# Routed tokens of a mixture of experts as full tiles of 256 and blocks of 128, in place of padded tiles of 256

**Profile.** How to read it: one execution, slowest core, us unless ns; L and a number is a source line. 1 busy time by engine, 2 the same in 40 slices (tenths; PEclk the granted TensorE clock), 3 DMA queues, 4 the chain that set the end, 5 groups by cost and what they waited for, 6 DMA issues and landing times. The chain is left out here.

```text
span 1361.1 us, 29482 instructions
## 1 busy us (share of the span) xinstructions
PE 1137.2 (84%) x8900; PEld 903.5 (66%) x8901; DVE 1025.4 (75%) x1803; ACT 666.2 (49%) x1798; POOL 634.2 (47%) x688
## 2 busy tenths in 40 slices
PE   6688878887217999999999999995888898977777
PEld 4466666674116988888988888792666666654333
DVE  4899999979794555555555555367999999977997
ACT  2587777765722232332322332344555555545665
POOL 4666656647732111111122111137888888754540
PEclk9799999997657999999999999998999999988999
DMA  4240000007302211111111121221110111000001
GB/s 160 97 152 1 0 1 0 1 1 249 123 0 81 81 49 46 46 53 48 46 46 50 48 48 47 89 59 31 33 32 24 31 32 32 16 1 1 32 31 62
DMA packets 51179, 67.34 MB, mean 49 GB/s; under 512 B 6708, under 2 KB 41648, under 8 KB 50993
## 3 DMA queue, kind: packets, MB, share of 16 engines
q1 hardware_dynamic: 44209, 47.69, 10.8%
q0 software_dynamic: 6912, 18.88, 5.1%
HBM read 47.95 MB, written 18.61 MB: 49 GB/s over the span
## 5 line engine op out<-in xcount | busy, mean ns | idle before, releaser
L1285 ACT ACTIVATE work<-banks,b_cols 128x256 f32<-128x256 f32 x312 | 131.0, 471 | 299.7 <-PE banks L1223 299.7
L563 ACT ACTIVATE work<-banks,nmax 128x77 f32<-128x77 f32 x1024 | 229.0, 391 | 2.3 <-DVE nmax L475 2.2
L1223 PE MATMUL banks<-work,region_a 128*128 128x256 f16 x1872 | 225.6, 274 | 0.9 <-DVE work L1296 0.9
L1238 PE MATMUL banks<-region_b,work 128*128 x1872 | 223.3, 273 | 0.0
L678 PE MATMUL banks<-region_b,work 128*128 128x256 f16 x1920 | 221.2, 273 | 1.9 <-DVE x_res L512 1.9
L678 PEld LDWEIGHTS banks<-region_b,work 128*128 128x128 f16 x1920 | 188.4, 98 | 24.3 <-DVE work L502 1.5
L1223 PEld LDWEIGHTS banks<-work,region_a 128*128 x1872 | 183.9, 98 | 23.8 <-issue 1.2
L1238 PEld LDWEIGHTS banks<-region_b,work 128*128 128x128 f16 x1872 | 181.5, 98 | 20.3
L1303 DVE CAST work<-work 128x512 f16<-128x512 f32 x156 | 66.3, 425 | 151.4 <-ACT work L1285 151.4
L571 ACT ACTIVATE work<-banks 128x1280 f16<-128x1280 f32 x64 | 79.3, 1239 | 179.2 <-PE banks L660 178.9
L1190 POOL COPY idx_ring<-slot_token 128x2 int32 (+1 forms) x41 | 7.5, 184 | 333.6 <-PE banks L1212 307.0
(11 more groups left out here) (219 smaller groups left out, 1811.7 us busy)
## 6 DMA issues: line engine op xcount, KB each, us to landing
ys<-work SPq DMA_DIRECT2D x39, 256.0 KB, 2.1
region_a<-in_L_ffn_W SPq DMA_DIRECT2D x31, 256.0 KB, 2.9
region_b<-in_L_ffn_W SPq DMA_DIRECT2D x7, 1024.0 KB, 8.3
x_res<-in_x SPq DMA_DIRECT2D x4, 1024.0 KB, 11.2
xs<-region_b SPq DMA_DIRECT2D x8, 512.0 KB, 3.7
out<-x_res SPq DMA_DIRECT2D x8, 512.0 KB, 2.9
wkv_early<-in_L_xattn_w_kv SPq DMA_DIRECT2D x6, 256.0 KB, 3.4
work<-xs,idx_ring POOLq DMA_INDIRECT x80, 2.8
```

Of the source, the lines that this page charges most:

```text
L563: nc.scalar.activation(S[:, par, h * SK:(h + 1) * SK], pS[:, b, at:at + SK], ACT.Exp, bias=nmax[:, par, h:h + 1], scale=softmax_scale).the ...
L1223: last = nc.tensor.matmul(banks[:, b, (f % 2) * TT:(f % 2) * TT + TT], wA[:, bass.ds(e, 1), o:o + P].rearrange("p a m -> p (a m)"), xgT[:, ...
L1238: last = nc.tensor.matmul(pY[:, s, :], hh[:, b, ph, k, s * P:(s + 1) * P], wB[:, bass.ds(e, 1), o:o + D].rearrange("p a m -> p (a m)"), st ...
L1285: nc.scalar.activation(hf[:, b % 2, k * TT:(k + 1) * TT], banks[:, b, k * TT:(k + 1) * TT], ACT.Gelu, bias=b1f[:, bass.ds(e * FC + (2 * b ...
```

**Starting point.**

- median of 3 runs: 1364.75 us (1362.62 to 1366.09)
- span of the profiled execution: 1361.1 us
- PE (TensorE matmul) busy: 1137.2 us, 84%
- DVE (VectorE) busy: 1025.4 us, 75%
- ACT (ScalarE) busy: 666.2 us, 49%
- POOL (GpSimd) busy: 634.2 us, 47%
- up-projection matmuls of the experts, L1223: 1872, 225.6 us busy
- down-projection matmuls, L1238: 1872, 223.3 us busy

**Reference program.**

```python
def _L0_ffn_ref(x, Wg, bg, W1, b1, W2, b2):
    D_MODEL, D_FF, NUM_EXPERTS, TOP_K = 256, 1024, 8, 2
    gate_logits = jnp.einsum('bsd,de->bse', x, Wg) + bg
    gate_probs = jax.nn.softmax(gate_logits, axis=-1)
    topk_probs, topk_idx = jax.lax.top_k(gate_probs, TOP_K)
    topk_probs = topk_probs / jnp.sum(topk_probs, axis=-1, keepdims=True)
    onehot = jax.nn.one_hot(topk_idx, NUM_EXPERTS, dtype=x.dtype)
    weights = jnp.einsum('bske,bsk->bse', onehot, topk_probs)
    h = jax.nn.gelu(jnp.einsum('bsd,edf->bsef', x, W1) + b1, approximate=False)
    y = jnp.einsum('bsef,efd->bsed', h, W2) + b2
    return jnp.einsum('bsed,bse->bsd', y, weights)

x = x + tanh(g_xattn[0]) * _L0_xattn_ref(_layernorm(x), ctx_1024, ...)
x = x + tanh(g_ffn[0])   * _L0_ffn_ref(_layernorm(x), ...)
x = x + tanh(g_xattn[1]) * _L1_xattn_ref(_layernorm(x), ctx_1024, ...)
x = x + tanh(g_ffn[1])   * _L1_ffn_ref(_layernorm(x), ...)
```

**Modification.** Routing now gives each expert `count // 256` full tiles, of which the first 25 in all are used as such. What is left of each expert's tokens goes into blocks of 128; 21 blocks hold every possible rest. In all 9088 slots stand in place of 9984. The expert stage runs the 25 tiles as before and then the 21 blocks in a pipeline of their own: a block uses two banks for its hidden layer (blocks alternate between banks 0, 1 and 2, 3), four GELUs of 128 columns for each bank, one gather of 128 rows, and one of two output buffers. A block's up-projection has 48 matmuls of 128 columns, its down-projection 24 of 256. The routing arithmetic on VectorE is longer, and semaphores of attention 0 are freed by GpSimd at the end of the expert stage for reuse.

```diff
-    NT = 2 * B * SQ // TT + E - 1
-    NH = 2 * (NT + 2)
+    NF = 2 * B * SQ // TT - (E - 1)
+    NR = (2 * B * SQ - NF * TT + E * (P - 1)) // P
+    NT = NF + NR
+    NS = 2 * NF + NR
+    NH = NS + NS % 2
...
+        held = {}
+
         def sem(name):
-            return ctx.enter_context(nc.semaphore(name))
+            held[name] = nc.alloc_semaphore(name=name)
+            return held[name]
+
+        def clear_of(prefix):
+
+            names = [name for name in held if name.startswith(prefix)]
+            nc.clear_and_free_semaphores([held.pop(name) for name in names])
...
                         link(nc.vector.tensor_tensor_scan(incl[:, e, :], ones_t, pTot[:, :, e], 0.0, ALU.mult, ALU.add))
-                    link(nc.vector.tensor_scalar(tiles_i[:, 0, :], incl[:, :, T - 1], float(TT - 1), None, ALU.add))
+                    count_e = incl[:, :, T - 1]
+                    link(nc.vector.tensor_copy(tiles_i[:, 0, :], count_e))
                     link(nc.vector.tensor_scalar(tiles_i[:, 1, :], tiles_i[:, 0, :], TT.bit_length() - 1, None, ALU.arith_shift_right))
-                    link(nc.vector.tensor_copy(tiles_f[:, 0, :], tiles_i[:, 1, :]))
-                    link(nc.vector.tensor_tensor_scan(tiles_f[:, 1, :], ones_t[:, 0:E], tiles_f[:, 0, :], 0.0, ALU.mult, ALU.add))
-                    link(nc.vector.tensor_tensor(tiles_f[:, 2, :], tiles_f[:, 1, :], tiles_f[:, 0, :], ALU.subtract))
-                    link(nc.vector.tensor_scalar(tiles_f[:, 2, :], tiles_f[:, 2, :], float(TT), None, ALU.mult))
+                    link(nc.vector.tensor_copy(full_n, tiles_i[:, 1, :]))
+                    link(nc.vector.tensor_tensor_scan(full_to, ones_t[:, 0:E], full_n, 0.0, ALU.mult, ALU.add))
+                    link(nc.vector.tensor_tensor(before_full, full_to, full_n, ALU.subtract))
+                    link(nc.vector.tensor_scalar(full_used, full_to, float(NF), None, ALU.min))
+                    link(nc.vector.tensor_scalar(full_from, before_full, float(NF), None, ALU.min))
+                    link(nc.vector.tensor_tensor(used, full_used, full_from, ALU.subtract))
+                    link(nc.vector.tensor_scalar(limit, used, float(TT), None, ALU.mult))
+                    link(nc.vector.tensor_tensor(left, count_e, limit, ALU.subtract))
+                    link(nc.vector.tensor_scalar(tiles_i[:, 2, :], left, float(P - 1), None, ALU.add))
+                    link(nc.vector.tensor_scalar(tiles_i[:, 3, :], tiles_i[:, 2, :], P.bit_length() - 1, None, ALU.arith_shift_right))
+                    link(nc.vector.tensor_copy(half_n, tiles_i[:, 3, :]))
+                    link(nc.vector.tensor_tensor_scan(half_to, ones_t[:, 0:E], half_n, 0.0, ALU.mult, ALU.add))
+                    link(nc.vector.tensor_scalar(base, full_from, float(TT), None, ALU.mult))
+                    link(nc.vector.tensor_tensor(shift, half_to, half_n, ALU.subtract))
+                    link(nc.vector.tensor_scalar(shift, shift, float(P), float(NF * TT), ALU.mult, ALU.add))
+                    link(nc.vector.tensor_tensor(shift, shift, base, ALU.subtract))
+                    link(nc.vector.tensor_tensor(shift, shift, limit, ALU.subtract))
                     link(nc.vector.tensor_tensor(tmp, incl.rearrange("p e t -> p t e"), pTot, ALU.subtract))
                     link(nc.vector.tensor_tensor(tmp, tmp, pPre, ALU.add))
-                    link(nc.vector.tensor_tensor(tmp, tmp, be(tiles_f[:, 2, :]), ALU.add))
+                    link(nc.vector.tensor_tensor(logits, tmp, be(limit), ALU.is_ge))
+                    link(nc.vector.tensor_tensor(logits, logits, be(shift), ALU.mult))
+                    link(nc.vector.tensor_tensor(tmp, tmp, be(base), ALU.add))
+                    link(nc.vector.tensor_tensor(tmp, tmp, logits, ALU.add))
...
-                    row = [1, NT, E]
-                    link(nc.vector.tensor_tensor(tile_cmp[0:1], iota_tile[0:1].unsqueeze(2).to_broadcast(row),
-                                                 tiles_f[0:1, 1, :].unsqueeze(1).to_broadcast(row), ALU.is_ge))
+                    for lo, hi, ends in ((0, NF, full_used), (NF, NT, half_to)):
+                        row = [1, hi - lo, E]
+                        link(nc.vector.tensor_tensor(tile_cmp[0:1, lo:hi], iota_tile[0:1, lo:hi].unsqueeze(2).to_broadcast(row),
+                                                     ends[0:1].unsqueeze(1).to_broadcast(row), ALU.is_ge))
...
+        pYh = [banks[:, 4, 0:D], banks[:, 6, 0:D]]
+        ys_t = ys.rearrange("(i p) d -> p i d", p=P)
+        ysb_h = [ysb[:, 0, :], ysb[:, 1, :]]
+        hh4 = hh.rearrange("p b s k (q n) -> p b s (k q) n", q=2)
+        BANKS_F, GELUS_F = 4 * NF, 2 * FC * NF // 2
...
+            def odd_even(eng, step, last_step):
+
+                with eng.Fori(0, (NR - 3) // 2) as i:
+                    step(2 * i + 1, 1, i)
+                    step(2 * i + 2, 0, i + 1)
+                step(NR - 2, 1, (NR - 2) // 2)
+                last_step(NR - 1, 0, (NR - 1) // 2)
...
+                    def write_half(h, par, pair):
+                        sp.wait_ge(s_ye, h + (NF + 1))
+                        sp.dma_start(ys_t[:, bass.ds(h + 2 * NF, 1), :].rearrange("p a d -> p (a d)"), ysb_h[par]).then_inc(s_ywh[par], 16)
...
+                    def half(h, par, pair):
+                        if isinstance(h, int) and h == 0:
+                            pool.wait_ge(s_gt2, NF)
+                        else:
+                            pool.wait_ge(s_gt2, h + (NF - 1))
+                        nc.gpsimd.tensor_copy(idx_ring[:, par, par:par + 1], slot_token[:, bass.ds(h + 2 * NF, 1)]).then_inc(s_gi, 1)
+                        pool.wait_ge(s_gi, h + (NF + 1))
+                        nc.gpsimd.tensor_tensor(small[:, 40:41], eps, eps, ALU.add)
+                        rows_of(h, par, par)
                     index(0, 0)
-                    pairs(pool, NT + 1, step)
+                    pairs(pool, NF - 1, step)
+                    wait(pool, s_gt2, NF - 1)
+                    pool.wait_ge(s_gi, NF)
                     for s in range(2):
-                        pool.wait_ge(s_xg[s], 16 * (NT + 1))
+                        rows_of(NF - 1, 0, s)
+                    half(0, 0, 0)
+                    odd_even(pool, half, half)
+                    for s in range(2):
+                        pool.wait_ge(s_xg[s], 16 * (NF + (NR + 1 - s) // 2))
+                    clear_of("xattn0_")
...
+                    def transposes_half(h, par, pair):
+                        if isinstance(h, int) and h == 0:
+                            pe.wait_ge(s_gx, NF)
+                        else:
+                            pe.wait_ge(s_gx, h + (NF - 1))
+                        pe.wait_ge(s_xg[par], 16 * pair + 16 * (NF + 1))
+                        for part in range(2):
+                            for c in range(C):
+                                last = nc.tensor.transpose(pXg[:, part, c, par * P:(par + 1) * P],
+                                                           xg[:, par, part * D + c * P:part * D + (c + 1) * P], ident16[:])
+                        last.then_inc(s_gt2, 1)
...
+                    def up_half(h, par, e, j):
+                        if isinstance(h, int) and h < 2:
+                            pe.wait_ge(s_ge, 2 * (bank_at(h, j) - 3))
+                        else:
+                            pe.wait_ge(s_ge, FC * h + (GELUS_F - 2 * FC + 4 * j + 4))
+                        for q in range(4):
+                            n = 0
+                            for pw, px in ((0, 0), (0, 1), (1, 0)):
+                                for c in range(C):
+                                    o = (2 * c + j) * 2 * Q1 + pw * Q1 + q * P
+                                    last = nc.tensor.matmul(
+                                        banks[:, 2 * par + j, q * P:(q + 1) * P],
+                                        wA[:, bass.ds(e, 1), o:o + P].rearrange("p a m -> p (a m)"),
+                                        xgT[:, px, c, par * P:(par + 1) * P], start=(n == 0), stop=(n == 3 * C - 1))
                                     n += 1
                         last.then_inc(s_up, 1)
...
+                    def down_half(h, par, e, j):
+                        pe.wait_ge(s_lo, 2 * h + (BANKS_F + j + 1))
+                        if j == 0:
+                            if isinstance(h, int) and h == 0:
+                                pe.wait_ge(s_ye, NF)
+                            else:
+                                pe.wait_ge(s_ye, h + (NF - 1))
+                        n = 0
+                        for ph, pw in ((0, 0), (1, 0), (0, 1)):
+                            for q in range(4):
+                                o = j * 2 * Q2 + pw * Q2 + q * D
+                                last = nc.tensor.matmul(
+                                    pYh[par], hh4[:, 2 * par + j, ph, q, :],
```

(159 more changed lines are left out.)

8 lines of the change are left out of this document (4 added, 4 removed).

**Estimate beforehand.** The prediction took TensorE's matmul time to bound the expert stage: -31 us there, +1.5 us for the wait at the end and +4 us for routing, about -25 us, giving 1339 us, range 1330 to 1354 us.

**Effect.** The edit cost 1.7% of the run time.

The changed kernel takes 1385.91 us (1381.53 to 1389.06, 4 runs) where the kernel before takes 1363.68 us on the same chip: a ratio of 1.0166, 95% interval 1.0149 to 1.0184. It is slower by 1.7%. The profiled execution spans 1379.8 us (1361.1 before).

A forecast was written before the change was run, and what follows sets the result against it.

The forecast's parts named there:

- That TensorE bounds the expert stage, and 39 tiles take 426 us: Expert stage before the change: TensorE has no gap, a 256 tile passes in 10.92 us; 25 remaining tiles take 273 us.
- That a block costs 5.8 us by its matmuls, and 21 blocks 122 us: Expert stage blocks: 52 matmuls at 62 ns plus 24 at 107 ns; the stage falls from 426 to 395 us, -31 us.
- That the chain from the up-projection through four GELUs and the split stays hidden: Blocks' hidden banks: about 3.0 us of other matmuls cover the wait, except at the very end, +1.5 us.
- That the routing adds 4 us: VectorE routing before the first tile: 13 more small operations, three of 128x256, less one-hot work; +4 us net.
- The way to the other side: TensorE blocks: register-addressed matmuls start no faster than 107 ns; block 8.0 us, 21 blocks 168 us, kernel about 1385 us; slower 0.08.

**Why the prediction was wrong.**

**The main cause.** The kernel became 22 us slower because in the blocks TensorE waits for its own sequencer. Weights are addressed by the expert's number, which is known only on the chip, so 48 register instructions for each block work out addresses between its 72 up- and down-projection matmuls, and loads of the number, indices and a branch for every two blocks come on top. A block has 5.5 us of matmuls to hide them and takes 8.2 us. In the up-projection one address instruction and the next are 124 ns apart on the sequencer, where a matmul of 128 columns takes 58 ns. With expert 0 written into TensorE's program of the blocks, so that the address instructions and the loads of the number go and the matmuls stay the same, the kernel took 1334.1 us where the changed kernel takes 1385.9 us and the kernel before 1363.7 us; with the loads of the number kept it took 1338.0 us. A tile of 256 has as many such instructions, and its 10.9 us of matmuls hide them all: with expert 0 written into all 39 tiles the kernel before took 1365.5 us against 1362.7 us as it stood, and its tile still 10.93 us.

**That TensorE bounds the expert stage, and 39 tiles take 426 us:** right. The 25 tiles left took 273.1 us, as forecast.

**That a block costs 5.8 us by its matmuls, and 21 blocks 122 us:** this is the step that failed. It added up the array's time (62 ns for 128 columns, 107 ns for 256) and took the issue of instructions to be free, because the trace of before showed no gap. But there each up-projection matmul lasts 107 ns, and four of six have an address instruction ahead of them, so that six matmuls (0.64 us) cover four instructions (0.50 us); a row without idle time tells that the hidden engine is not slower than that, and not how much faster it is. The trace of before held the missing price in its records of control instructions: the same 124 ns (median of 1054), and in each pass over two tiles only 4.6 of 21.9 us in which the sequencer paused for more than 0.4 us. Two blocks have nearly the same control work, and their matmuls leave 11.1 us for it. The blocks took 173.1 us in the profiled execution. The array's own price was right: with expert 0 fixed the blocks took 120.9 us (695.93 to 816.80 us), against 122 us forecast. The missing term is sequencer time. By the ends of the stage it is 44.4 us for the addresses (44 ns for each of 1008) and 7.5 us for the loads kept with a fixed expert. The parts overlap, so the terms depend on the order in which they are taken away: with addresses left in registers, writing the 21 blocks out and loading each number once gave 19 us (1367.2 us; 18.7 us by the stage's end), of which 6.8 us by the stage's end came back with the second load.

**That the chain from the up-projection through four GELUs and the split stays hidden:** right. It takes 2.4 us from the first GELU to the end of the split where the expert is fixed, 0.07 us before the matmuls that use it, and TensorE doesn't wait for it except at the end of the stage, 1.0 us (the forecast was 1.5 us). One more wait of 1.0 us, which the forecast left out, stands at the first block, where the last tile's result has to leave its bank.

**That the routing adds 4 us:** near. The first transposes of the stage start 3.2 us later, since the one-hot work, smaller by 10 columns for each of eight groups, gives back a part of 4.1 us. As forecast, the small operations took 0.17 and 1.99 us in turn while GpSimd split weights, and 0.17 us each afterwards.

**The way to the other side** was named: a matmul with a weight address from a register starts no faster than 107 ns, a block costs 8.0 us, the kernel 1385 us. The time came out there. The forecast had given slower a chance of 0.08 and same 0.04, against 0.88 for faster. That the total fits so well is in part luck, for the mechanism is this one in kind but not in detail: up-projection matmuls take 73 to 85 ns (1.76 to 2.05 us for 24), and the rest of a block's 8.2 us is idle time at its loads and at the head of the loop's pass. The chance was too low: the only 128-column row was that of the transposes, whose addresses are fixed, and nothing in the rows showed how fast short matmuls with changing register addresses can be issued.

**A smaller part** is TensorE's clock. After the idle 1.8 us at the head of a pass it fell in four of the nine passes, as here from 705 to 710 us in the changed kernel (length, busy us of PE, PEld, DVE, ACT, POOL, granted clock, DMA share, GB/s):

```profile
705.00:710.00 5.00, 4.97 (x47) 4.11 (x45) 1.72 (x4) 1.14 (x4) 1.36 (x3) 0.66 0.08 21
706.30:709.10 2.80, 2.80 (x19) 2.18 (x18) 1.01 (x2) 1.14 (x4) 1.36 (x3) 0.52 0.00 0
710.00:715.00 5.00, 4.91 (x58) 3.96 (x56) 1.28 (x3) 1.69 (x7) 0.22 (x2) 1.00 0.10 34
...
735.00:740.00 5.00, 3.42 (x39) 2.70 (x36) 1.12 (x2) 0.81 (x4) 0.00 (x0) 1.00 0.08 27
```

In the low stretch, between 706.3 and 709.1 us, the granted clock is 0.52, the level of 1.2 GHz, and 12 loads of the down-projection take 2.38 in place of 1.24 us. Still the four passes with such a stretch take 16.6 to 16.8 us and the five without 16.3 to 16.4 us, for the sequencer sets the pace in both: 0.2 to 0.4 us in the passes concerned, some 1.1 us in all.

The Trainium skill puts 128 columns at 55.8 ns from start to start at the full clock (TensorE: Matmul & The Clock Gate, section "Wait — 56ns, not 53.3ns?"); with the expert fixed 58 ns were measured, which agrees within 4%. On loops it says that a taken branch whose target has left the fetched window of instructions stalls for a new fetch (Runtime: NRT & Kernel Launch, section Instruction fetch mechanics). Here the loop shows no sign of it: between 702 and 852 us, all nine passes, the instruction queues moved two packets, while the written-out program moved 18 between 700 and 850 us and was faster. Advanced Engine Details and Errata of the Trainium skill (Control Flow Timing) gives about 108 ns for a compare-and-branch. In this case's traces the loop's branch lasts 0.21 us and the next instruction comes 0.27 us after its start, which is more; but the 1.3 us that a pass cost are far above either, so the branch instruction alone doesn't explain them.

**What to carry to other kernels.**

Halving the columns of a matmul halves only the array's time; register instructions for its addresses, loads of a value, indices and branches stay, and they cost nothing only as long as the array is slower than they are. Before a tile with addresses from registers is made smaller, count its control instructions, set them against the new matmul time (here an address instruction every 124 ns beside matmuls of 58 ns), and test the bound cheaply by fixing the register to a constant. The 21 blocks stand in place of 155.4 us, 7.4 us a block, and the routing's 3.2 us come off that, so the break-even was a block of 7.25 us: the layout with fewer slots pays only if a block's control work is cut below that. Writing out the loop alone reached 7.2 us a block, and the kernel took 1367.2 us, still 0.3% more than before.

**What the runs showed of the hardware.**

- On TensorE's sequencer an address instruction ahead of a matmul of 128 columns was followed by the next instruction after 124 ns, in the kernel before as in the changed one. Where the sequencer was the bound, 1008 of them cost 44 ns each net of what the matmuls hid; under matmuls of 107 ns they cost nothing visible.
- One pass of a loop on TensorE cost 1.3 us more than the same work written out: 0.27 us for the branch, and by subtraction 1.0 us for 15 register instructions.
- One load of a value from memory into TensorE's register, with what belongs to it, cost 0.7 us where the sequencer was the bound (0.65 us on the sequencer, by the trace), and 7.5 us in all for 31 where the addresses were fixed.
- With TensorE's clock halved for about 3 us of a pass the pass grew by only 0.2 to 0.4 us, because the array was not the bound.
